# Three PSUM banks of cell pairs, one shared with the transform, and another order at the tile end, in a graph network's second layer

## The edit

`gps` becomes three banks, each for a pair of cells; gather, copy and their semaphores count pairs (25 a tile) rather than batches. `agg` is no longer a bank of its own but the first 128 columns of the third one, and the gather of pair 2 waits until `close` of the tile before has read it. At the tile's end TensorE's order becomes: last scatter, the next tile's first gather, the transpose of the last segment, transform. VectorE moves that last segment after the next tile's targets of batch 1.

```diff
@@ -1019,9 +1019,10 @@
         csr = spare16[:, 0:NPAD].rearrange("p (g c) -> p g c", g=NSEG)
         cdr = spare16[:, NPAD:].rearrange("p (g c) -> p g c", g=NSEG)
         zps = pb("zps", [P, QUARTERS, 512])
-        gps = pb("gps", [P, 2, 512])
+        GBANKS = 3
+        gps = pb("gps", [P, GBANKS, 512])
         tps = pb("tps", [P, 512])[:, :].bitcast(F16)[:, 0:SW]
-        agg = pb("agg", [P, 512])
+        agg = gps[:, GBANKS - 1, 0:D]
 
         x_in, hl_made, hl_out = sem("x_in"), sem("hl_made"), sem("hl_out")
         srow_in = [sem(f"srow_in{i}") for i in range(SPIECES)]
@@ -1033,11 +1034,15 @@
         turned, cd_act, cd_dve, pen_made = sem("turned"), sem("cd_act"), sem("cd_dve"), sem("pen_made")
         turn = sem("turn")
         NB = len(BATCHES)
+        PAIRS = [(c, min(c + 2, LEFT)) for c in range(0, LEFT, 2)]
+        NPAIR = len(PAIRS)
+        pairs = lambda b: [h for h, (lo, hi) in enumerate(PAIRS) if lo in BATCHES[b]]
         BY_ACT = (1, 3, 5)
         BY_DVE = (0, 2, 4, 6)
-        TURN_AT = {1: 0, 3: 1, 5: 2, 7: 3, 9: 4, 11: 5, 12: 6}
+        TURN_AT = {1: 0, 3: 1, 5: 2, 7: 3, 9: 4, 11: 5}
+        LAST_TURN = NSEG - 1
         PIECE_AT = {0: 0, 1: 1, 4: 2, 6: 3, 9: 4}
-        MOVE_AT = (3, 5, 7, 9, 11, 12, 12)
+        MOVE_AT = (3, 5, 7, 9, 11, 12)
         block = ctx.enter_context(nc.Block())
 
         def wait_moved(e, t, g):
@@ -1116,19 +1121,20 @@
             def run():
                 def gather(t, b):
 
-                    e.wait_ge(g_sb, t * NB + b)
                     e.wait_ge(s_made, t * SPIECES + (min(BATCHES[b][-1], OWN) // SPIECE + 1))
-                    for i, c in enumerate(BATCHES[b]):
-                        if c == LEFT:
-                            continue
-                        rows = hl[:, bass.ds(t, 1), :].rearrange("p a f -> p (a f)") if c == OWN else hl[:, c, :]
-                        m = e.matmul(gps[:, i // 2, i % 2 * 2 * D:(i % 2 + 1) * 2 * D],
-                                     shot[:, c // SPIECE, c % SPIECE * P:(c % SPIECE + 1) * P], rows, start=True, stop=True)
-                    m.then_inc(g_ps, 1)
+                    for h in pairs(b):
+                        e.wait_ge(g_sb, t * NPAIR + (h - GBANKS + 1 if 0 < h - GBANKS + 1 else 0))
+                        if h == GBANKS - 1:
+                            e.wait_ge(agg_free, t)
+                        for c in range(*PAIRS[h]):
+                            rows = hl[:, bass.ds(t, 1), :].rearrange("p a f -> p (a f)") if c == OWN else hl[:, c, :]
+                            m = e.matmul(gps[:, h % GBANKS, c % 2 * 2 * D:(c % 2 + 1) * 2 * D],
+                                         shot[:, c // SPIECE, c % SPIECE * P:(c % SPIECE + 1) * P], rows, start=True, stop=True)
+                        m.then_inc(g_ps, 1)
 
                 def scatter(t, b):
 
-                    e.wait_ge(g_sb, t * NB + (b + 1))
+                    e.wait_ge(g_sb, t * NPAIR + (pairs(b)[-1] + 1))
                     e.wait_ge(o_made, t * NB + (b + 1))
                     if b == LASTB:
                         e.wait_ge(left_in, (t + 1) * 16)
@@ -1158,20 +1164,27 @@
                     e.wait_ge(z_sb, t + 1)
                     e.wait_ge(agg_free, t)
                     for r in range(RELATIONS):
-                        m = e.matmul(agg[:, 0:D], zsb[:, r, :], k.wr[:, 1, r * D:(r + 1) * D],
+                        m = e.matmul(agg, zsb[:, r, :], k.wr[:, 1, r * D:(r + 1) * D],
                                      start=r == 0, stop=r == RELATIONS - 1)
                     m.then_inc(agg_ps, 1)
 
-                e.wait_ge(hl_made, NSEG)
-                with e.Fori(0, NT) as t:
-                    gather(t, 0)
+                def tile(t, final):
                     for b in range(1, NB):
                         gather(t, b)
                         scatter(t, b - 1)
                         if b in TURN_AT:
                             turn_counts(t, TURN_AT[b])
                     scatter(t, LASTB)
+                    if not final:
+                        gather(t + 1, 0)
+                    turn_counts(t, LAST_TURN)
                     transform(t)
+
+                e.wait_ge(hl_made, NSEG)
+                gather(0, 0)
+                with e.Fori(0, NT - 1) as t:
+                    tile(t, False)
+                tile(NT - 1, True)
 
             only(e, k, False, run)
 
@@ -1180,11 +1193,11 @@
             def run():
                 with e.Fori(0, NT) as t:
                     for b in range(NB):
-                        e.wait_ge(g_ps, t * NB + (b + 1))
                         e.wait_ge(scattered, t * NB + (b - (GSLOTS - 1) + 1 if GSLOTS - 1 <= b < LASTB else 0))
-                        n = len([c for c in BATCHES[b] if c != LEFT])
-                        e.activation(grow[:, gslot(b), 0:n, :], gps[:, :, :].rearrange("p a (i f) -> p (a i) f", i=2)[:, 0:n, :],
-                                     ACT.Copy).then_inc(g_sb, 1)
+                        for h in pairs(b):
+                            e.wait_ge(g_ps, t * NPAIR + (h + 1))
+                            e.activation(grow[:, gslot(b), PAIRS[h][0] % BATCH:(PAIRS[h][1] - 1) % BATCH + 1, :],
+                                         gps[:, h % GBANKS, :].rearrange("p (i f) -> p i f", i=2), ACT.Copy).then_inc(g_sb, 1)
                         if TURN_AT.get(b) in BY_ACT:
                             g = TURN_AT[b]
                             e.wait_ge(turned, t * NSEG + (g + 1))
@@ -1217,7 +1230,7 @@
                     done = next(b for b in range(NB) if min((i + 1) * SPIECE - 1, OWN) in BATCHES[b])
                     e.wait_ge(srow_in[i], (t + 1) * 16)
                     if not first:
-                        e.wait_ge(g_ps, t * NB - (NB - done - 1))
+                        e.wait_ge(g_ps, t * NPAIR - (NPAIR - 1 - pairs(done)[-1]))
                     e.tensor_scalar(shot[:, i, :], srow[:, i, :], k.pcol1[:, 0:1], None, ALU.is_equal).then_inc(s_made, 1)
 
                 def targets(t, b, first):
@@ -1245,7 +1258,7 @@
                 def close(t):
 
                     e.wait_ge(agg_ps, t + 1)
-                    e.scalar_tensor_tensor(h[:, :], agg[:, 0:D], k.norm[:, bass.ds(t, 1)],
+                    e.scalar_tensor_tensor(h[:, :], agg, k.norm[:, bass.ds(t, 1)],
                                            k.self_[:, bass.ds(t, 1), :].rearrange("p a f -> p (a f)"), ALU.mult, ALU.add)
                     e.drain().then_inc(agg_free, 1)
                     e.tensor_tensor(h[:, :], h[:, :], k.bns[:, 1, :], ALU.mult)
@@ -1264,11 +1277,12 @@
                         if b in PIECE_AT:
                             piece(t, PIECE_AT[b], first)
                         targets(t, b, first)
+                        if b == 1 and not first:
+                            move_counts(t - 1, LAST_TURN)
                         if b == OSLOTS - 2 and not first:
                             close(t - 1)
-                        for g in range(NSEG):
-                            if MOVE_AT[g] == b:
-                                move_counts(t, g)
+                        if b in MOVE_AT:
+                            move_counts(t, MOVE_AT.index(b))
 
                 with e.Fori(0, NSEG) as tb:
                     split(tb)
@@ -1278,6 +1292,7 @@
                 tile(0, True)
                 with e.Fori(1, NT) as t:
                     tile(t, False)
+                move_counts(NT - 1, LAST_TURN)
                 close(NT - 1)
                 normalize(e, k, 1)
```

## The program it belongs to

```python
def _L0_gnn_ref(node_feat, W_emb, b_emb, bases, w_coe, self_loop, bn_gamma, bn_beta, bn_mean, bn_var, src, dst, etype):
    h = node_feat @ W_emb + b_emb
    norm = _edge_norm(etype, dst, h.dtype)
    for l in range(L):                                   # L = 2
        W = jnp.einsum('rb,bdf->rdf', w_coe[l], bases[l])
        T = jnp.einsum('nd,rdf->rnf', h, W)
        msg = T[etype, src] * norm
        agg = jax.ops.segment_sum(msg, dst, num_segments=N)
        h = agg + h @ self_loop[l]
        h = bn_gamma[l] * (h - bn_mean[l]) * jax.lax.rsqrt(bn_var[l] + BN_EPS) + bn_beta[l]
        h = jax.nn.relu(h)
    return h
...
x = _layernorm(x + _L0_gnn_ref(x, ..., src, dst, edge_type_8), axis=-1)
x = _layernorm(x + _L1_gnn_ref(x, src, dst), axis=-1)
x = _layernorm(x + _L2_gnn_ref(x, edge_index, ...), axis=-1)
x = _layernorm(x + _L3_gnn_ref(x, edge_attr_128, src, dst), axis=-1)
```

## The kernel as it stood

| | before |
|---|---|
| median of 3 runs | 5994.14 us (5991.57 to 5995.65) |
| profiled execution, its own time | 5988.14 us |
| its span in the profile | 5986.3 us |
| mean granted TensorE clock | 0.859 of full speed |
| busy over the span: PE / DVE / ACT / POOL | 72% / 70% / 31% / 41% |
| window 2700 to 3900 us (38 tile ends): scatter L1141 PE busy, mean | 523.2 us, 270 ns |
| same window: gather L1125 PE busy, mean | 298.7 us, 275 ns |
| same window: copy of gathered rows L1186 ACT busy, mean | 500.2 us, 991 ns |
| same window: scatter one-hots L1230 DVE busy, mean | 415.3 us, 280 ns |

### Its profile

One profiled execution on the slowest core, in us unless ns is written; L12 is line 12 of the kernel. 1 busy time (PEld: TensorE's weight loads), 2 busy tenths in 40 slices (PEclk: granted clock), 3 DMA queues, 4 the chain that ended last, 5 costly groups with the idle time before them and its releaser, 6 DMA issues. The chain is left out here.

```text
span 5986.3 us, 157212 instructions
## 1 busy us (share of the span) xinstructions
PE 4286.0 (72%) x54120; PEld 3243.5 (54%) x54121; DVE 4198.1 (70%) x9549; ACT 1875.1 (31%) x2646; POOL 2481.3 (41%) x2045
## 2 busy tenths in 40 slices
PE   5666666666666666665888888888793566666697
PEld 2344554455544544453666666666452566666687
DVE  4377777777777777776666666666206899999833
ACT  2111111111111111112555555555001455555500
POOL 0477666666666666660000000000000677777400
PEclk8878877888778777887999999999896788888899
DMA  5444444444444444444777777776781444444388
GB/s 197 164 132 131 128 126 127 128 128 122 119 128 126 127 127 127 128 121 155 229 229 227 230 229 228 228 230 210 268 263 70 158 150 150 150 150 150 114 277 253
DMA packets 701388, 1008.75 MB, mean 169 GB/s; under 512 B 147635, under 2 KB 607774, under 8 KB 688126
## 3 DMA queue, kind: packets, MB, share of 16 engines
q1 hardware_dynamic: 618290, 779.49, 40.9%
q0 software_dynamic: 56448, 115.72, 7.6%
q10 hardware_dynamic: 26572, 112.71, 4.9%
HBM read 728.15 MB, written 279.47 MB: 168 GB/s over the span
## 5 line engine op out<-in xcount | busy, mean ns | idle before, releaser
L619 POOL DMA_INDIRECT f_rows<-table,f_recs x1715 | 1685.0, 982 | 926.2 <-issue 622.2
L710 PE MATMUL f_acc<-f_rows,f_hot 128*128 128x264 f32 x3430 | 1127.8, 490 | 743.9 <-DVE f_rows L946 714.8
L710 PEld LDWEIGHTS f_acc<-f_rows,f_hot 128*128 128x128 f32 x3430 | 811.0, 246 | 952.9 <-issue 481.8
L1994 PE MATMUL a_psum<-state_and_spare,a_weights 128*128 (+1 forms) x4802 | 649.9, 305 | 303.3 <-POOL a_weights L1944 152.4
L1944 POOL TENSOR_TENSOR a_weights<-a_powers,a_counts 128x896 f32<-128x896 f16 x245 | 724.3, 2963 | 332.7 <-ACT a_powers L2034 306.6
L1994 PEld LDWEIGHTS a_psum<-state_and_spare,a_weights 128*128 128x128 f32 x4802 | 639.6, 220 | 317.0 <-issue 212.2
L1186 ACT ACTIVATE g_grow<-g_gps 128x1024 f16<-128x1024 f32 (+1 forms) x637 | 630.5, 990 | 520.0 <-PE g_gps L1125 520.0
L1141 PE MATMUL g_zps<-g_ohot,g_grow 32*128 32x256 f16 x19992 | 661.2, 269 | 0.0
L1108 POOL DMA_INDIRECT g_grow<-high_low_rows,g_lcur x49 | 54.5, 1112 | 1424.9 <-DVE g_lcur L1262 1310.5
L1141 PEld LDWEIGHTS g_zps<-g_ohot,g_grow 32*128 32x128 f16 x19992 | 458.9, 93 | 154.2 <-issue 124.3
L1230 DVE TENSOR_SCALAR g_ohot<-count,slot_target 128x256 f16<-128x256 f16 x2499 | 522.6, 280 | 0.3 <-PE g_zps L1141 0.2
(11 more groups left out here) (273 smaller groups left out, 5929.2 us busy)
## 6 DMA issues: line engine op xcount, KB each, us to landing
f_rows<-in_edge_attr SPq DMA_DIRECT2D x343, 320.0 KB, 3.2
g_srow<-slot_sources SPq DMA_DIRECT2D x245, 320.0 KB, 4.5
counts_by_source_f<-state_and_spare ACTq DMA_DIRECT2D x49, 1568.0 KB, 7.0
state_and_spare<-counts_by_source_f SPq DMA_DIRECT2D x343, 224.0 KB, 2.5
counts_by_destination_f<-state_and_spare SPq DMA_DIRECT2D x343, 224.0 KB, 2.9
no_edge_penalty<-g_pen SPq DMA_DIRECT2D x343, 224.0 KB, 3.1
s_ring<-counts_by_destination_f SPq DMA_DIRECT2D x98, 784.0 KB, 4.3
a_pen<-no_edge_penalty SPq DMA_DIRECT2D x49, 1568.0 KB, 10.1
```

Source lines behind the costliest of these rows:

```text
L619: e.indirect_dma_start(out=rows[:, j, 0:D], out_offset=None, in_=k.table_d[0], in_offset=bass.IndirectOffsetOnAxis(ap=recs[:, j, 4:5].bitc ...
L710: m = e.matmul(acc[:, 0:GW], hot[:, j, :], rows[:, j, :], start=j == 0, stop=j == SLOTS - 1)
L1994: m = e.matmul(psum[:, 4 + i // 3, i % 3 * (D + 4):i % 3 * (D + 4) + D + 1], weights[:, j, i * P:(i + 1) * P], k.msg[:, bass.ds(hb * SEG + ...
```

## Timing with the edit

The edit saved 1.1% of the run time.

The median went from 5994.9 to 5932.1 us (5926.0 to 5935.9, 4 runs each); the ratio is 0.9893, 95% interval 0.9876 to 0.9910, so 1.1% faster. The forecast was 5975 us. The profiled execution after took 5929.7 us, with a span of 5927.9 us and a granted TensorE clock of 0.857.

A forecast was written before the change was run, and what follows sets the result against it. The prediction took TensorE to set the pace in the second layer, held up only by ScalarE. Its terms, -0.7 + 0.3 = -0.4 us a tile, times 49, gave -20 us: 5975 us, range 5932 to 6016.

The forecast's parts named there:

- the middle's term: Mid-tile in the second layer: gathers waiting only for the pair three before bring back about 0.7 us a tile.
- The end's term: At the tile's end: z eviction's wait is covered, but the second gather waits for `close`, losing 0.3 us a tile.
- The one to slower: VectorE reaches `close` 1 us later than reckoned; the tile grows 0.6 us, to 6024 us; slower had chance 0.26.
- The one to 5926 us: At the tile's end, `close` comes early and up to 1.4 us a tile return, giving 5926 us.
- Copies split in two: On ScalarE: two copies of 0.59 us replace one of 1.02 us, and ScalarE has room for the added instructions.

## Looking back

### Why the prediction was right in direction and wrong in size

The *middle* of a tile is the stretch of TensorE's work from its second gather (batch 1) to the transpose of segment 5; the *end* runs from there to the next tile's second gather.

**The cause.** The kernel became 63 us faster because cells are handed from TensorE to ScalarE in pairs through three banks. That shortens the middle of each of 49 tiles from 20.69 to 19.13 us, by 1.56; the tile's end grows by 0.22 us, from 7.76 to 7.98. With the banks alone and the old order, the middle is shorter by 1.57 us and the end longer by 0.68, and the kernel took 5945.3 us against 5985.2; the new order, put on top of that, takes 0.46 us off the end. With the new order alone the middle is the same to 0.01 us.

**The step that failed: the middle's term.** The prediction reckoned that a gather, once it need only wait for the pair three before it, would bring back 0.7 us in the middle; it was 1.56. The mechanism was right; both parts of the sum, the waits there (1.4 us) less those that stay (0.6 us), were mis-sized.

- It took the 1.4 us from the profile's list of matmul waits (96.0 us before gathers in 38 tiles, 2.5 us a tile, less 1.1 at the end). The steps, from one batch's gather to the next one's, show more. After the change an unhindered step without a transpose takes 1.52 us, and one with a transpose 1.92. The ten steps in the middle of one tile before, 1.93, 1.72, 1.92, 2.25, 1.92, 1.79, 1.93, 2.09, 1.92 and 1.72 us, are together 2.0 us above these floors. The list holds only three of these waits, 0.66, 0.20 and 0.50 us. It left out two gaps of about 0.14 us, where only the weight load's row names the wait for ScalarE. And all five are 0.06 to 0.07 us longer than the gap in the record: an unhindered gather starts that much before the recorded end of the scatter ahead of it (after the change 3210.37 against 3209.39 + 1.05).
- It left 0.3 us twice a tile, where ScalarE's copy of a transposed segment stands before the two copies of a batch, and rounded the rest down. Measured, the steps there are 0.26 and 0.18 us over the floor, 0.44 together. 2.0 less 0.44 is the 1.56. Of the 0.86 us missed, 0.6 lie in the waits, 0.16 in what stays and 0.1 in the rounding.

**The end's term was right.** The prediction said that hiding the z eviction would be handed over to VectorE, because the second gather must wait until `close` has read the shared bank, and put that at 0.3 us a tile; it was 0.22. (It wrote that the bank is free at 3226.95; its own terms, 3226.86 less 0.36 plus 0.35, give 3226.85. With the 0.18 us that passed in the trace after from the end of `close` to the gather, 3203.31 to 3203.49, they still make 0.3.) The wait is 1.70 us a tile in the trace after. It is the sharing that causes it: with `close` moved two batches of targets forward, nothing else changed, the wait fell to 0.71 us and the time to 0.9805 of before; with the transform's output in its own bank and only two banks of pairs the wait was gone and the ratio was 0.9789, against 0.9893 for the change as made.

**What the prediction did not see: the parts get in each other's way.** The new order alone, with the old two banks, shortens a tile by 1.86 us (ratio 0.9856); the banks alone, in the old order, 0.89 (ratio 0.9931). Together they give 1.34 rather than 2.75, less than the order alone, for the order makes the second gather ready at the transform's end, and the shared bank makes it wait.

**The stated ways to other times.** The one to slower was that VectorE would come to `close` 1 us later than reckoned. From the end of its penalty of segment 5 (3197.06 + 0.39) to `close` (3202.97) it took 5.52 us; the reckoning was 5.97 less a wait of 0.36 us, 5.61. So it came 0.1 us early. The one to 5926 us was a `close` that comes early and returns up to 1.4 us a tile. That the measured 5932 us (1.34 us a tile) lies near it is chance: the time came out of the middle.

**Copies split in two are cheap on ScalarE**, as reckoned: 599 ns for 512 columns, two in a row 1.09 us, where one of 1024 took 1.02. The Trainium skill ("ScalarE: Activation LUTs", section "What ACT_TABLE_LOAD costs") gives an instruction with immediate scale and bias 186 ns plus 0.833 ns a column, and about 93 ns of overlap between neighbours. By an estimate from these figures 512 columns are 613 ns and two in a row 1.13 us: the trace agrees within 0.04 us.

### What to carry to other kernels

To size the wait that a deeper buffer removes, measure the loop's step from start to start against its quickest steps; a list of waits leaves out the short ones and the ends of pipelined work. When a buffer is shared to make room for another, ask who reads it last and where that read stands in its engine's order: here, in the new order, the third bank was worth 0.51 us a tile, and its sharing cost 1.89. Try the two halves of a change alone before taking both.

### What the runs showed that was not expected

The new order alone shortened the tile's end by 1.85 us rather than the 1.5 expected. Two of TensorE's waits are gone, 1.13 us for the z eviction and 1.11 us for the first batch's copy, which both run beside other work of TensorE's now. One of 0.29 us for ScalarE has come before the last scatter, and a gap of 0.08 us stays before the transform (3220.14 against 3219.51 + 0.55): 1.87 us in sum.

Splitting batches into pairs, with two banks as before, gave two thirds of the middle's gain (1.05 of 1.56 us): TensorE can start on half a batch as soon as half of the earlier one is out. In that run a gather of four cells, begun while ScalarE was still copying, took 0.88 us where others take 0.61, and its weight loads started in two groups, each after a wait for a copy.
